# Attention scores passed head by head through TensorE, ScalarE and VectorE, with the weighted values of two steps issued together

**Trace summary.** The page is one execution under the profiler, slowest core; times in us unless marked ns, Lnnn a source line. Parts: engine busy times, 40 slices in busy tenths (PEclk is TensorE's granted clock), DMA queues, the critical chain, the costliest instruction groups (busy, mean ns, idle before and its releaser), DMA issues.

```text
span 4188.6 us, 60703 instructions
## 1 busy us (share of the span) xinstructions
PE 4007.5 (96%) x23172; PEld 1647.4 (39%) x23172; DVE 3172.0 (76%) x3572; ACT 2958.5 (71%) x3650; POOL 3432.2 (82%) x1737
## 2 busy tenths in 40 slices
PE   5789999999999999999999999999999999999996
PEld 2324443444443344443344444344444444333333
DVE  1578778877778777778777878777877877877773
ACT  3677777777777777777777777777777777666662
POOL 2578888888888888888888888888888888888784
PEclk7899999999999999999999999999999999999998
DMA  6733455433544435344453335543355443523300
GB/s 192 221 108 97 124 152 161 121 114 105 160 145 124 125 120 162 109 128 126 141 164 108 111 116 157 161 126 111 96 161 146 131 121 107 160 88 95 91 21 16
DMA packets 441926, 525.93 MB, mean 126 GB/s; under 512 B 22304, under 2 KB 352032, under 8 KB 441632
## 3 DMA queue, kind: packets, MB, share of 16 engines
q1 hardware_dynamic: 441632, 522.02, 42.4%
HBM read 404.50 MB, written 117.44 MB: 125 GB/s over the span
## 4 chain that ended last, share of the span: by engine, by line
PE 80%; DVE 8%; ACT 4%; issue 4%; POOL 3%; DMA 1%; SPq 0%; DVEq 0%; POOLq 0%; ACTq 0%
PE slot L729 20%; PE ctx_ps L760 19%; PE bank L791 11%; PE den_ps L743 9%; PE bank L800 9%; DVE probs L1131 5%; PE bank L696 4%; PE bank L774 3%; PE bank L676 2%; ACT slot L1037 2%; PE bank L704 2%; POOL pairs L1429 1%; DVE ctxT L1155 1%; POOL pairs L1436 1%; DMA adj_rows<-in_adj 1%
## 5 line engine op out<-in xcount | busy, mean ns | idle before, releaser
L1131 DVE TENSOR_TENSOR probs<-slot,mask 128x1024 f32<-128x1024 f32 x2048 | 2467.9, 1219 | 746.7 <-ACT slot L1037 675.3
L1429 POOL TENSOR_TENSOR pairs<-probs 128x1024 f32<-128x1024 f32 x1024 | 2399.1, 2364 | 539.6 <-DVE probs L1131 422.8
L1037 ACT ACTIVATE slot<-slot 128x1024 f32<-128x1024 f32 x2048 | 2060.4, 1011 | 1071.3 <-PE slot L729 1067.5
L729 PE MATMUL slot<-q_stack,k_stack 128*128 128x512 f16 x4096 | 1220.9, 383 | 69.1 <-DVE probs L1131 59.1
L760 PE MATMUL ctx_ps<-probs,v_sb 128*32 128x512 f32 x8192 | 1081.8, 600 | 0.0
L729 PEld LDWEIGHTS slot<-q_stack,k_stack 128*128 128x128 f16 x4096 | 305.3, 98 | 1184.1 <-DVE probs L1131 690.7
L791 PE MATMUL bank<-yT,w_sb 128*128 128x512 f32 x1024 | 518.7, 601 | 1.0 <-ACT yT L982 1.0
L800 PE MATMUL bank<-w_sb,mlp 128*128 128x256 f32 x2048 | 517.8, 384 | 0.0
L743 PE MATMUL den_ps<-pairs,ones 128*32 128x512 f32 x3584 | 471.6, 604 | 3.9 <-POOL pairs L1429 3.9
L800 PEld LDWEIGHTS bank<-w_sb,mlp 128*128 128x128 f32 x2048 | 382.3, 190 | 154.5 <-issue 53.3
L760 PEld LDWEIGHTS ctx_ps<-probs,v_sb 128*32 128x32 f32 x8192 | 204.4, 109 | 519.1 <-issue 487.7
(11 more groups left out here) (95 smaller groups left out, 2381.2 us busy)
## 6 DMA issues: line engine op xcount, KB each, us to landing
adj_cols<-in_adj SPq DMA_DIRECT2D x256, 512.0 KB, 3.9
adj_rows<-in_adj SPq DMA_DIRECT2D x256, 512.0 KB, 4.5
qk_dram<-mlp SPq DMA_DIRECT2D x64, 512.0 KB, 4.3
q_stack<-qk_dram SPq DMA_DIRECT2D x256, 128.0 KB, 5.4
k_stack<-qk_dram SPq DMA_DIRECT2D x56, 512.0 KB, 7.5
y<-h_dram SPq DMA_DIRECT2D x32, 512.0 KB, 4.5
yT<-in_x SPq DMA_DIRECT2D x32, 512.0 KB, 5.5
out<-z SPq DMA_DIRECT2D x32, 512.0 KB, 4.9
```

What stands on the lines that cost most here:

```text
L729: mm = pe.matmul(slots[half][:, e, :], k_stack[:, h, kt * P:(kt + 1) * P], q_stack[:, h, :], start=True, stop=True)
L1037: act.activation(slots[half][:], slots[half][:], ACT.Exp, scale=EXP_SCALE) \
L1131: dve.tensor_tensor(probs[:, s % PR, 2 * half:2 * half + 2, :], slots[half][:], mask[:, at:at + 1, :].to_broadcast([P, 2, T]), ALU.mult).t ...
L1429: gp.tensor_tensor(pairs[:, m % 2, heads], probs[:, a, heads], probs[:, a + 1, heads], ALU.add) \
```

**Timings so far.**

| what | value |
|---|---|
| time of the profiled execution | 4190.34 us |
| its span | 4188.6 us |
| TensorE matmuls, busy | 4007.5 us, 96% |
| VectorE, busy | 3172.0 us, 76% |
| ScalarE, busy | 2958.5 us, 71% |
| GpSimd, busy | 3432.2 us, 82% |
| chain that ended last | PE 80%, DVE 8%, ACT 4%, issue 4%, POOL 3%, DMA 1% |
| weight load of the scores (PEld L729) waiting for DVE probs L1131 | 690.7 us, 1004 times |
| ScalarE, one 128x512 copy out of PSUM (L962), mean | 589 ns |

**Reference program.**

```python
h = jnp.maximum(_layernorm(x), 0.0)
allowed = (adj > 0) | (jnp.swapaxes(adj, 1, 2) > 0) | eye
q, k, v = heads(split(h @ Wqkv.T + bqkv))
scores = jnp.einsum('bhqd,bhkd->bhqk', q * scale, k)
scores = jnp.where(allowed[:, None], scores, -jnp.inf)
ctx = jnp.einsum('bhqk,bhkd->bhqd', softmax(scores), v)
y = _layernorm(h + ctx @ Wo.T + bo)
y = _layernorm(y + relu(y @ W1.T + b1) @ W2.T + b2)
return x + y
```

**Patch.** Every head has now its own count in `scored`, `exp_done` and `masked` (four a step in place of two). The exponential and the mask product are issued per head, 128x512 in place of 128x1024, and the scores of a head wait for the same head of the step before. Weighted values are issued in odd steps alone, for two steps at once; denominators stay in even steps. The tables that place all pieces are replaced; a few lines of them are shown.

```diff
--- before.py
+++ after.py
...
-         "K1a": (7, 2), "K1b": (8, 0), "V0a": (9, 0), "V0b": (9, 1), "V1a": (10, 0), "M2": (10, 0), "V1b": (11, 2),
+         "K1a": (7, 2), "K1b": (8, 0), "V0a": (8, 0), "V0b": (9, 1), "V1a": (10, 0), "M2": (10, 1), "V1b": (11, 2),
...
-         "C7a": (21, 2), "M5": (22, 0), "C7b": (23, 0), "D0a": (23, 2), "D0b": (24, 0), "N": (24, 2),
-         "D0c": (25, 0), "D0d": (25, 1), "D1a": (26, 0), "M6": (26, 0), "D1b": (26, 1), "D1c": (27, 0),
...
+         "C7a": (21, 1), "M5": (22, 0), "C7b": (22, 1), "D0a": (23, 2), "D0b": (24, 0), "N": (24, 1),
+         "D0c": (24, 1), "D0d": (25, 1), "D1a": (26, 0), "M6": (26, 1), "D1b": (26, 2), "D1c": (26, 2),
...
-DVE_AT = {"zs3": (0, 1), "z_agg": (0, 1), "M0": (2, 0), "turn1": (3, 0), "recip1": (3, 1), "scale1": (4, 0),
+DVE_AT = {"zs3": (0, 0), "z_agg": (0, 1), "M0": (2, 0), "turn1": (2, 1), "recip1": (3, 1), "scale1": (4, 0),
...
-POOL_AT = {"z_pow": (0, 0), "diag0": (0, 0), "zg": (2, 0), "zo": (2, 0), "diag1": (2, 1), "res": (3, 0),
+POOL_AT = {"z_pow": (0, 0), "diag0": (0, 0), "zg": (1, 1), "diag1": (2, 0), "zo": (2, 1), "res": (3, 0),
...
@@ -564,7 +565,7 @@
                 for i in range(STEPS):
                     for tag in SP_STEPS.get(i, []):
                         if tag == "q1" and u.att and n:
-                            sp.wait_ge(scored, 2 * n * STEPS)
+                            sp.wait_ge(scored, HG * n * STEPS)
                             load_q(n, 1)
                         elif tag[:3] == "k1_" and u.att and n and q == 0:
                             load_k(b, 1, int(tag[3]))
@@ -607,7 +608,7 @@
                             wait_h_stored(sp, n)
                             sp.dma_start(y[:], tokens(h_dram, n)).then_inc(y_loaded, 16)
                         elif tag == "q0" and n + 1 < UNITS:
-                            sp.wait_ge(scored, 2 * (n * STEPS + KT))
+                            sp.wait_ge(scored, HG * (n * STEPS + KT))
                             load_q(n + 1, 0)
                         elif tag[:3] == "k0_" and n + 1 < UNITS and q == QT - 1:
                             load_k(b + 1, 0, int(tag[3]))
@@ -722,13 +723,13 @@
                         pe.wait_ge(k_loaded[g], 64 * (n // QT))
                 if n == 0 and g == 0 and kt % TJ == 0 and half == 0:
                     pe.wait_ge(k_chunk_loaded[kt // TJ], 64)
-                o = 2 * (n * STEPS + i) + half
-                wait(pe, masked, o - 1)
                 for e in range(2):
-                    h = HG * g + 2 * half + e
-                    mm = pe.matmul(slots[half][:, e, :], k_stack[:, h, kt * P:(kt + 1) * P], q_stack[:, h, :],
-                                   start=True, stop=True)
-                mm.then_inc(scored, 1)
+                    j = 2 * half + e
+
+                    wait(pe, masked, HG * (n * STEPS + i - 1) + j + 1)
+                    h = HG * g + j
+                    pe.matmul(slots[half][:, e, :], k_stack[:, h, kt * P:(kt + 1) * P], q_stack[:, h, :],
+                              start=True, stop=True).then_inc(scored, 1)
 
             def denominators(n, k):
                 m, r = sums[k]
@@ -747,7 +748,7 @@
             def weighted_values(s):
                 n, i = divmod(s, STEPS)
                 g, kt = divmod(i, KT)
-                pe.wait_ge(masked, 2 * s + 2)
+                pe.wait_ge(masked, HG * (s + 1))
                 if kt == 0:
                     wait(pe, ctx_copied, n * G + g)
                     if n == 0 and g == 0:
@@ -843,8 +844,10 @@
                                 if 0 <= (s - t) // STEPS < UNITS:
                                     for k in den_steps.get(t, []):
                                         denominators((s - t) // STEPS, k)
-                            if 0 <= s - LAG < UNITS * STEPS:
-                                weighted_values(s - LAG)
+                            if s % 2:
+                                for t in (s - LAG - 1, s - LAG):
+                                    if 0 <= t < UNITS * STEPS:
+                                        weighted_values(t)
                         for tag in PE_STEPS.get((i, phase), []):
                             if u.piece(tag):
                                 piece(u, tag)
@@ -1032,10 +1035,10 @@
                 for i in range(STEPS):
                     for half in range(2):
                         if u.att:
-                            o = 2 * (n * STEPS + i) + half
-                            act.wait_ge(scored, o + 1)
-                            act.activation(slots[half][:], slots[half][:], ACT.Exp, scale=EXP_SCALE) \
-                                .then_inc(exp_done, 1)
+                            for e in range(2):
+                                act.wait_ge(scored, HG * (n * STEPS + i) + 2 * half + e + 1)
+                                act.activation(slots[half][:, e, :], slots[half][:, e, :], ACT.Exp, scale=EXP_SCALE) \
+                                    .then_inc(exp_done, 1)
                         for tag in ACT_STEPS.get((i, half), []):
                             if tag[:4] == "sign":
                                 if u.mask is not None:
@@ -1126,10 +1129,12 @@
                     wait(dve, pv_done, s - PR + 1)
                     if s % 2 == 0:
                         wait(dve, pairs_made, 2 * (s // 2 - 1))
-                dve.wait_ge(exp_done, 2 * s + half + 1)
                 at = (n % 2) * KT + i % KT
-                dve.tensor_tensor(probs[:, s % PR, 2 * half:2 * half + 2, :], slots[half][:],
-                                  mask[:, at:at + 1, :].to_broadcast([P, 2, T]), ALU.mult).then_inc(masked, 1)
+                for e in range(2):
+                    j = 2 * half + e
+                    dve.wait_ge(exp_done, HG * s + j + 1)
+                    dve.tensor_tensor(probs[:, s % PR, j, :], slots[half][:, e, :], mask[:, at, :], ALU.mult) \
+                        .then_inc(masked, 1)
 
             def quad_half(n, r, half):
                 heads = slice(2 * half, 2 * half + 2)
@@ -1417,7 +1422,7 @@
                     gp.tensor_tensor(z[:], z[:], x_res, ALU.add).then_inc(out_made, 1)
 
             def pair(m, half):
-                gp.wait_ge(masked, 2 * (2 * m + 1) + half + 1)
+                gp.wait_ge(masked, HG * (2 * m + 1) + 2 * half + 2)
                 if half == 0 and m >= 2:
                     n, before = divmod(m - 2, PAIRS)
                     if before // 2 in quad_engine and before % 2 == 0:
```

More of the change, by code:

```diff
@@ L51 @@
 PE_AT = {"T0": (0, 0), "T1": (0, 1), "Q0a": (1, 1), "Q0b": (1, 1), "Q1a": (2, 0), "M0": (2, 1), "Q1b": (3, 0),
[9 rows of a table removed]
-ACT_AT = {"T0": (0, 0), "T1": (0, 1), "z_eps": (1, 0), "Q0": (1, 1), "sign0": (1, 1), "copy1": (2, 0),
[6 rows of a table removed]
-DVE_AT = {"zs3": (0, 1), "z_agg": (0, 1), "M0": (2, 0), "turn1": (3, 0), "recip1": (3, 1), "scale1": (4, 0),
[4 rows of a table removed]
-POOL_AT = {"z_pow": (0, 0), "diag0": (0, 0), "zg": (2, 0), "zo": (2, 0), "diag1": (2, 1), "res": (3, 0),
[3 rows of a table removed]
-SP_AT = {"rows0": 0, "q1": 0, "k1_0": 0, "rows1": 2, "cols1": 3, "k1_1": 4, "k1_2": 4, "cols2": 6, "k1_3": 7,
[3 rows of a table removed]
[9 rows of a table added]
+ACT_AT = {"T0": (0, 0), "T1": (0, 1), "sign0": (1, 0), "z_eps": (1, 0), "Q0": (1, 1), "zn01": (2, 0), "Q1": (3, 0),
[6 rows of a table added]
+DVE_AT = {"zs3": (0, 0), "z_agg": (0, 1), "M0": (2, 0), "turn1": (2, 1), "recip1": (3, 1), "scale1": (4, 0),
[4 rows of a table added]
+POOL_AT = {"z_pow": (0, 0), "diag0": (0, 0), "zg": (1, 1), "diag1": (2, 0), "zo": (2, 1), "res": (3, 0),
[3 rows of a table added]
+SP_AT = {"rows0": 0, "q1": 0, "rows1": 2, "cols1": 3, "k1_0": 3, "k1_1": 4, "k1_2": 4, "k1_3": 6, "vg1": 6,
[4 rows of a table added]
 START_PIECES = ("T0", "T1", "Q0", "Q1", "K0", "K1", "V0", "V1", "N", "Ma", "Mb")
```

**Forecast.** The prediction took TensorE to bound the kernel, with matmuls filling 96% of the span. It summed 4189 - 15 (shape changes) - 40 (slot waits) - 5 (hidden waits) + 5 (crowded pieces) = 4134 us, range 4075 to 4205 us.

**Outcome.** The edit saved 0.54% of the run time.

The changed kernel takes 4169.04 us (median of 5 runs, 4165.95 to 4170.22) where the kernel before took 4190.99 us beside it (5 runs). The ratio is 0.9946, with a 95% interval of 0.9931 to 0.996: about 22 us faster, where 55 us were forecast. The profiled execution's span is 4167.3 us.

The account below looks back on a forecast made before the run.

Parts of the forecast that it names:

- TensorE bounds the kernel: Whole kernel: TensorE's matmuls fill 96% of the span; only its waits and wide-narrow changes can give a gain.
- Two narrow runs of TensorE fewer in a unit: TensorE, changes between wide and narrow matmuls: 2 x 32 x 0.24, about 15 us less.
- A slot of the scores comes back about a microsecond sooner by head: Scores' matmuls waiting for VectorE to empty a slot: two thirds of 59.1 us idle go, 40 us.
- 5 us of hidden ones: TensorE's busy time: some 5 us of short waits hidden there go too.
- less 5 us where pieces crowd: Turn and scaling of denominators with the output projection behind: VectorE is already waited for, 5 us given back.
- VectorE would gain 280 us of work and ScalarE 340 us: Masks and exponentials issued by head: VectorE reaches 82% and ScalarE 79%, both below TensorE.
- The step that failed: Weighted values in odd steps: one narrow run there, even steps only where denominators are due; about 15 us less.
- The rival of the prediction: VectorE's extra 280 us fall where pieces make it late, 2 us a unit: near 4215 us; slower by over 0.2%, 0.17.

**Why the time fell by 22 us and not by 55.**

The change has two parts that pull against each other. Passing the scores head by head, alone, made the kernel 55 us faster (4132.43 against 4187.76 us). Issuing the weighted values of two steps together then took 31 us back (4163.57 us with both, pieces in their old places). Pairing cost that much because it moves TensorE's work out of even steps into odd ones: in steps 6 to 17 of a unit the waits at the scores of odd steps went from 3.0 to 25.8 us. Runs show this cause for those twelve steps; for most of the others it is read from the traces alone. The new places of the pieces changed nothing clear of noise: 0.9946 of the kernel before with them, 0.9945 without.

Point by point:

- **TensorE bounds the kernel and only its waits and its changes of shape can move the time.** This held. The matmuls' own work between the first and the last score is about 3561 us in every kernel, and of the 22 us, 17 are changes of shape and 5 are waits.
- **Two narrow runs of TensorE fewer in a unit, 0.24 us each, 15 us.** This held: 1027 runs became 958, and 69 x 0.244 us is 17 us. The Trainium skill, TensorEngine Tiling (Array Packing), section Key Properties, says that changing the tiling mode drains TensorE; the traces agree, with 0.13 us more on the way into a narrow run and 0.11 us on the way out.
- **A slot of the scores comes back about a microsecond sooner by head, and 40 us of waits go, with 5 us of hidden ones, less 5 us where pieces crowd.** As a price for passing by heads this was right but small: with it alone the waits fell by 61 us, from 160 to 99 us, and the time by 55 us. Of the 61 us, 29 were idle time before the scores (59.1 to 30.6 us), where 40 were forecast, and 6 before the output projection. The other 26 us or so hid in TensorE's busy time, where 5 were forecast.
- **VectorE would gain 280 us of work and ScalarE 340 us.** Too high: the busy time rose by 112 us (3172.0 to 3283.7) and by 115 us (2958.5 to 3073.9). The prediction took the mean durations of single 128x512 instructions, 678 and 589 ns. But instructions that stand back to back overlap: the mask products last 681 ns each and fill 2576.8 / 4096 = 629 ns each of VectorE's time, the exponentials last 583 ns and fill 2164.5 / 4096 = 528 ns. It changed nothing in the sum, which charged 5 us for it.
- **The step that failed is the one that counted pairing, the weighted values of two steps issued together, as runs saved and nothing else**: the prediction said that after the change odd steps have one narrow run and even ones only where denominators are due, and priced that at 15 us less. It didn't ask how long each step then is. Pairing carries eight narrow passes, 0.86 us of TensorE work, out of every even step into an odd one. With passing by heads alone, the passes are split 16 in even steps and 8 in odd ones, and in steps 6 to 17 of a unit even steps lasted 3.95 us and odd ones 3.52 us; with pairing added 3.01 and 4.49 us. ScalarE and VectorE have the same four exponentials and four mask products in both, and their pieces besides, so the scores behind a short step find their slots not yet read. Waits in the whole kernel rose by 50 us (99 to 149). Less the 17 us of saved runs that is 33 us, and the time rose by 31 us, where a gain of 15 us was forecast.

That it is the split of the load, and not the long run or the later values, was shown for steps 6 to 17 of the units. With denominators moved to odd steps and nothing paired, the waits at the scores of odd steps were 25.9 us, as with pairing (25.8 us). With the values paired in even steps and denominators in odd ones they were 3.0 us, as with passing by heads alone (3.0 us). The total times of these two kernels, 4342.54 and 4335.67 us, don't show it. Each has some 195 us of waits around a unit's end, where VectorE waits for GpSimd, most likely because denominators come late, and TensorE's mean granted clock was 0.978 and 0.980, against 0.986 with heads alone. In these twelve steps waits at the scores of even steps fell while those of odd steps rose, so they carry only 6 of some 50 us. In steps 3 to 5 (about 23 us) and 18 to 29 (about 25 us) the extra waits also lie in odd steps. There the kernels were not built to be compared, but one step fits. In step 29 TensorE waited 10.9 us with pairing, 11.0 us with denominators in odd steps and nothing paired, and 0.7 us with passing by heads alone; the step in front has eight narrow passes in the first two kernels and sixteen in the third. For the rest of those steps the split as the cause is not shown.

The same reading says why pairing could not come without heads. Pairing with passing by halves took 4376.04 us, 188 us slower than the kernel before. A slot's round is then two scores, 1.01 us of exponential and 1.22 us of mask, and a short even step seems to have no room for it: most of the new waits stand in odd steps. With the changed kernel's places and halves it was 4336.93 us. With the pieces in their old places, heads are worth 55 us without pairing and 212 us with it (4376.04 against 4163.57 us).

The rival of the prediction was VectorE late where pieces crowd, with 4215 us. (Its 2 us a unit make 64 us in 32 units, and less the 15 us of saved runs that would give 4238 us.) It was not what took the gain: with heads alone VectorE's busy time rose by 109 us, as much as in the changed kernel, and the kernel was 55 us faster. But a part of the rival is there. The output projection waited 34.3 us for the scaled context, against 14.5 us before and 11.2 us with both code changes in the old places, so the new places brought it. The waits of TensorE, before and with both code changes in the old places:

```profile
PE bank L774 <- DVE ctxT L1155: 14.5, 32, 4.8
PE bank L774 <- DVE ctxT L1159: 11.2, 5, 4.5
```

The total did not grow by it, so the new places gave about as much back elsewhere. In the changed kernel the chain of waits runs there through the scaling on VectorE:

```profile
2133.90 0.68 DVE probs L1136
2134.58 1.82 DVE ctxT L1160
2136.41 0.14 issue
2136.54 1.97 PE bank L775 x8
```

**What to carry to other kernels.**

Moving work of the bounding engine from one step to the next is not free, even if its sum stays or falls: for each step, compare what that engine has to do with what the engines behind it need before they give a buffer back. Finer passing shortens that round and pays by itself; here it was worth 55 us, more than the whole change, and part of what it bought was spent on covering the uneven steps. When a change has several parts, price each with the others absent, and each with the others present: in the old places the same pairing cost 188 us with halves and 31 us with heads.

**What the runs showed of the hardware.**

Splitting a ScalarE or VectorE instruction in two cost less than the durations of single ones suggest. A 128x512 mask product lasts 681 ns, but added only 629 ns of busy time, so two fill 1.26 us. One of 128x1024 filled 2467.9 / 2048 = 1.21 us in the kernel before. For the exponential it is 2 x 0.528 = 1.06 us against 1.01 us. Each split cost about 50 ns.

The scaling of the context on VectorE, 128x512 with both inputs in SBUF, takes 0.67 to 0.68 us at one of its two places in a unit, and 1.65 us before and mostly 1.85 us after at the other. At the other place a GpSimd addition of about 2.4 us was under way in every unit before and in 30 of 32 after, and each time the scaling ended 0.55 us after that addition. The timeline of the changed kernel:

```profile
2133.48 2.37 POOL L1418 TENSOR_TENSOR z<-z,rows 128x1024 f32<-128x1024 f32 x1
...
2134.50 1.89 DVE L1160 TENSOR_TENSOR ctxT<-ctxT,rden 128x512 f32<-128x512 f32 x1
```

The Trainium skill, SBUF — State Buffer, section Who interferes with whom, says that a VectorE instruction with two SBUF inputs contends with a GpSimd one that reads SBUF, and calls the shared port pair an exclusive lock. The trace agrees, with 1.85 us against 0.68 us. The mask products, with one input in PSUM, did not slow down: in the changed kernel they took 682 ns where a GpSimd instruction ran beside them and 679 ns where none did.
